# Row and column factors of the balancing chains in PSUM banks, logarithm and exponential issued in pairs, and every second output sum split between ScalarE and GpSimd

## The diff under test

1. The exponential of a tick writes its 128x64 result into a PSUM bank (`uv_at`, by the table `PLACE`) instead of a tile in SBUF, and the product reads it there: chain 0 in bank 1, chains 1 and 2 in banks 6 and 7 during attention slots, in banks 2 and 3 during output slots, chain 3 in bank 2 from slot 20 on. To free these banks, both parities of group share bank 0 (projection, query) and bank 2 (attention output, logits), the branch table has bank 3 alone, and from group 8 on the four score tiles are packed into banks 4 and 5 (`score_of`, `scores_of`). Output slots wait for the last product out of banks 6 and 7 before they write there.
2. On ACT the exponential of a chain comes right behind its logarithm.
3. In output slots, of the four pairs of a half, pairs 1 and 3 are no longer added by DVE: ACT copies the 128x512 PSUM bank into SBUF (`evict`), and POOL adds it to `x` (`add`). POOL's spreading of the next group is interleaved with these sums. DVE keeps pairs 0 and 2.

```diff
+def uv_bank(slot, c):
+    if slot < NGRP:
+        return (1, 6, 7, None)[c]
+    if c == 3 and slot < 20:
+        return None
+    return (None, 2, 3, 2)[c]
...
+        def held(half, j):
+            return soft[:, half, j - 1:j + 1, :].rearrange("p n c -> p (n c)")
+
+        def uv_at(c, n):
+            bank = PLACE[c, n]
+            return uv[c] if bank is None else ps[:, bank, 0:4 * CP]
...
             def xb(g, w):
-                    if body:
-                        pe.wait_ge(q_ok[u], body)
-                        pe.wait_ge(bt_ok[u], body)
+                    if g:
+                        pe.wait_ge(q_ok[1 - u], body + u)
+                        pe.wait_ge(bt_ok[1 - u], body + u)
...
-                        mm = pe.matmul(ps[32 * j:32 * j + 32, u, w * P:(w + 1) * P],
+                        mm = pe.matmul(ps[32 * j:32 * j + 32, 0, w * P:(w + 1) * P],
...
             def score(g):
-                for j in range(4):
-                    pe.matmul(ps[:, 4 + j, 0:H * T], btc[32 * j:32 * j + 32, u, 0:P],
+                for j in (0, 2, 1, 3) if g >= PACKED else range(4):
+                    if g >= PACKED and j == 1:
+                        pe.wait_ge(s_mm[u], 4 * body + 2)
+                    pe.matmul(score_of(g, j), btc[32 * j:32 * j + 32, u, 0:P],
...
             def attend(g):
-                if body:
-                    pe.wait_ge(ms_ok[u], body)
+                if g:
+                    pe.wait_ge(ms_ok[1 - u], body + u)
...
             def final(g, half):
-                            pe.wait_ge(f_ok[j], 2 * g + half)
+                            pe.wait_ge(f_ev[j // 2] if j % 2 else f_ok[j], 2 * g + half)
...
+            def last_weighed():
+                for c, bank in BORROWED:
+                    pe.wait_ge(k_w[c], weighed(last_in(c, bank) + 1))
             for k in range(2):
                 turn_u(0, k)
+            last_weighed()
...
             def k_recip(c, n, row):
-                act.activation(uv[c], (lrow if row else lcol)[c], ACT.Exp, scale=-1.0
+                act.activation(uv_at(c, n), (lrow if row else lcol)[c], ACT.Exp, scale=-1.0
...
             def ticks(slot, k, pts):
                 for turn in rounds(slot, k, pts):
                     for c, m in turn:
                         tick_first(c, m)
-                    for c, m in turn:
                         tick_last(c, m)
...
+            def evict(g, half, j):
+                act.wait_ge(f_mm[j], 2 * g + half + 1)
+                if g:
+                    act.wait_ge(f_ok[j], 2 * g + half - 1)
+                act.activation(held(half, j), ps[:, 4 + j, :], ACT.Copy).then_inc(f_ev[j // 2], 1)
...
                 for k in range(C_PTS):
+                    if k % 2 == 1:
+                        evict(g, k // 4, k % 4)
                     ticks(NGRP + g, k, C_PTS)
...
             def k_weigh(c, n, row):
-                                  bc(uv[c].rearrange("p (t j) -> p t j", j=4), 2,
+                                  bc(uv_at(c, n - 1).rearrange("p (t j) -> p t j", j=4), 2,
...
             for g in range(NGRP):
                 for k in range(C_PTS):
-                    add(g, k // 4, k % 4)
-                    ticks(NGRP + g, k, C_PTS)
+                    if g == 0 and k == 0:
+                        ticks(NGRP, 0, C_PTS)
+                    if k % 2 == 0:
+                        add(g, k // 4, k % 4)
+                    if g or k:
+                        ticks(NGRP + g, k, C_PTS)
...
+            def add(g, half, j):
+                pool.wait_ge(f_ev[j // 2], 2 * g + half + 1)
+                if half == 0:
+                    pool.wait_ge(x_in[2 * u + j // 2], 16 * (NBODY + body + 1))
+                v = xt[:, u, j, half * 512:(half + 1) * 512]
+                pool.tensor_tensor(v, v, held(half, j), ALU.add).then_inc(f_ok[j], 1)
...
             for g in range(NGRP):
-                if g % 4 == 0:
-                    pool.wait_ge(d_ok[g // 4], 2)
-                for j in range(4):
-                    spread_u2(g, j)
-                if g + 1 < NGRP:
-                    attn_rows(g + 1)
+                if g == 0:
+                    pool.wait_ge(d_ok[0], 2)
+                    for j in range(4):
+                        spread_u2(0, j)
+                if g + 1 < NGRP and (g + 1) % 4 == 0:
+                    pool.wait_ge(d_ok[(g + 1) // 4], 2)
+                for half in range(2):
+                    if g + 1 < NGRP:
+                        spread_u2(g + 1, 2 * half)
+                        spread_u2(g + 1, 2 * half + 1)
+                    add(g, half, 1)
+                    if g + 1 < NGRP and half:
+                        attn_rows(g + 1)
+                    add(g, half, 3)
```

More of the change, by code:

```diff
@@ L52 @@
 A_PTS, C_PTS = 12, 8
+PACKED = 8
 BRANCH = [0] * 4 + [1] * 4 + [2] * 6 + [0] * 2
@@ L69, in rounds, with uv_places, last_in, weighed @@
         yield [(c, n0 + r) for c, n0, n1 in todo if n0 + r < n1]
+def uv_bank(slot, c):
[4 more added lines that the diff above has]
+    return (None, 2, 3, 2)[c]
+def uv_places():
+    place = {}
+    for slot in range(2 * NGRP):
+        pts = A_PTS if slot < NGRP else C_PTS
+        for k in range(pts):
+            for turn in rounds(slot, k, pts):
+                for c, m in turn:
+                    if m == 3 or 4 <= m < 52:
+                        place[c, m - 3] = uv_bank(slot, c)
+                    elif m == 54 or 55 <= m < 103:
+                        place[c, m - 4] = uv_bank(slot, c)
+    return place
+PLACE = uv_places()
+BORROWED = ((1, 6), (2, 7))
+def last_in(c, bank):
+    return max(n for n in range(2 * HALF) if PLACE.get((c, n)) == bank)
+def weighed(n):
+    return n if n < HALF else n - 1
 def program(nc, io):
@@ L201, in program @@
         s_mm = sem("s_mm", 2); s_abs = sem("s_abs", 2); s_e = sem("s_e", 2); s_ln = sem("s_ln", 2)
-        s_min = sem("s_min", 2); s_exp = sem("s_exp", 2); p_ok = sem("p_ok", 2); p_ok2 = sem("p_ok2", 2)
+        s_min = sem("s_min", 2); s_exp = sem("s_exp", 2); p_ok = sem("p_ok", 2)
         o_mm = sem("o_mm", 2); obd_ok = sem("obd_ok", 2); oc_ok = sem("oc_ok", 2)
@@ L214, in program, with score_of, scores_of @@
         u_ok = sem("u_ok", 2); ut_mm = sem("ut_mm", 2); ut_ok = sem("ut_ok", 2)
-        f_mm = sem("f_mm", 4); f_ok = sem("f_ok", 4); out_ok = sem("out_ok", 4)
+        f_mm = sem("f_mm", 4); f_ok = sem("f_ok", 4); f_ev = sem("f_ev", 2); out_ok = sem("out_ok", 4)
         def bc(ap, axis, shape):
             return ap.unsqueeze(axis).broadcast_to(shape)
+        def score_of(g, j):
+            return ps[:, 4 + j // 2, H * T * (j % 2):H * T * (j % 2 + 1)] if g >= PACKED \
+                else ps[:, 4 + j, 0:H * T]
+        def scores_of(g, k):
+            return ps[:, 4 + k, :].rearrange("p (j c) -> p j c", j=2) if g >= PACKED \
+                else ps[:, 4 + 2 * k:6 + 2 * k, 0:H * T]
+        def held(half, j):
[3 more added lines that the diff above has]
+            return uv[c] if bank is None else ps[:, bank, 0:4 * CP]
         def doubles(s):
@@ L419, in l_table, with branch @@
                 mm.then_inc(tl_t, 1)
-            def branch(d, u):
+            def branch(d):
                 g, j0 = d // 2, 2 * (d % 2)
@@ L427, in branch @@
                         c = 2 * j + k
-                        mm = pe.matmul(ps[:, 2 + u, (j - j0) * HD:(j - j0 + 1) * HD],
+                        mm = pe.matmul(ps[:, 3, (j - j0) * HD:(j - j0 + 1) * HD],
                                        a2_tab[:, c * D + g * P:c * D + (g + 1) * P],
@@ L457, in turn @@
                 pe.wait_ge(bn_ok[u], 2 * body + 2)
-                pe.transpose(ps[:, u, 256:384], btc[:, u, 0:P], ident)
+                pe.transpose(ps[:, 0, 256:384], btc[:, u, 0:P], ident)
             def query(g):
@@ L464, in query @@
                 for h in range(H):
-                    mm = pe.matmul(ps[:, u, h * T:(h + 1) * T], mbd[:, u, h, :],
+                    mm = pe.matmul(ps[:, 0, h * T:(h + 1) * T], mbd[:, u, h, :],
                                    btc[:, u, P:P + T], start=True, stop=True)
@@ L483, in attend @@
                 u, body = g % 2, g // 2
-                pe.wait_ge(p_ok[u], body + 1)
-                pe.wait_ge(p_ok2[u], body + 1)
+                pe.wait_ge(p_ok[u], 2 * body + 2)
                 pe.wait_ge(bt_ok[u], body + 1)
-                if body:
-                    pe.wait_ge(ms_ok[u], body)
+                if g:
+                    pe.wait_ge(ms_ok[1 - u], body + u)
                 else:
@@ L491, in attend @@
                     pe.wait_ge(tl_ev2, 4)
-                if doubles(g):
-                    pe.wait_ge(tw_ev, doubles(g))
                 for j in range(4):
-                    pe.matmul(ps[32 * j:32 * j + 32, 2 + u, 0:H * T],
+                    pe.matmul(ps[32 * j:32 * j + 32, 2, 0:H * T],
                               bn1[:, u, 32 * j:32 * j + 32], prob[:, u, j, :], start=True,
@@ L504, in cross @@
                 for h in range(H):
```

(50 more changed lines are left out.)

## The computation

```python
Bx = einsum('bni,bri->bnr', x, B1[id1]);  c = einsum('bnr,bor->bno', Bx, A1[id1])
Q, K, V = c * q_bind, c * k_bind, c * v_bind            # per head, 4 heads of 256
x = x + where(causal, sigmoid(4 * scale * Q @ K.T), 0) @ V
h = einsum('bnr,bor->bno', einsum('bni,bri->bnr', x, B2[id2]), A2[id2])
n = h * rsqrt(mean(h * h) + eps)
Z = ((n @ W_res.T).reshape(B, T, 4, 4) + H_res_base) / tau
for _ in range(50):                                       # u, v start at zero
    u = -logsumexp(Z + v[..., None, :], axis=-1)
    v = -logsumexp(Z + u[..., :, None], axis=-2)
H_res = g * exp(Z + u[..., :, None] + v[..., None, :]) + (1 - g) * I
H_pre, H_post = softmax(n @ W_pre.T + b), softmax(n @ W_post.T + b)
x = x + H_res @ streams(h) + H_post * ((H_pre @ streams(h)) @ W_branch)
```

## The kernel as it stood

| | before |
|---|---|
| time, median of 3 runs | 781.88 us (781.67 to 783.19) |
| profiled execution: its own time / span | 781.15 us / 779.4 us |
| PE busy | 524.9 us (67%) |
| DVE busy | 518.1 us (66%) |
| ACT busy | 315.9 us (41%) |
| POOL busy | 205.3 us (26%) |

### One profiled run, no edit

One profiled execution on the slowest core, in us unless ns is written; L12 is line 12 of the kernel. 1 busy time (PEld: TensorE's weight loads), 2 busy tenths in 40 slices (PEclk: granted clock), 3 DMA queues, 4 the chain that ended last, 5 costly groups with the idle time before them and its releaser, 6 DMA issues.

```text
span 779.4 us, 15032 instructions
## 1 busy us (share of the span) xinstructions
PE 524.9 (67%) x5260; PEld 364.0 (47%) x5260; DVE 518.1 (66%) x1218; ACT 315.9 (41%) x1120; POOL 205.3 (26%) x212
## 2 busy tenths in 40 slices
PE   4295577777756656734533477676878789889896
PEld 3274465555545544523421244343544455456553
DVE  5100233666677687687788769999999899994332
ACT  0032154355554456455465424354344444341110
POOL 0110366333320331230210432311321333344430
PEclk9787589766667666857575586757797789999999
DMA  7977539848342553533363004564668679999997
GB/s 289 360 293 247 165 85 307 281 137 261 130 136 64 182 178 90 198 136 92 116 221 129 27 28 154 171 234 167 228 235 296 209 275 339 314 337 339 408 381 290
DMA packets 92047, 166.19 MB, mean 213 GB/s; under 512 B 12406, under 2 KB 62339, under 8 KB 90883
## 3 DMA queue, kind: packets, MB, share of 16 engines
q1 hardware_dynamic: 86850, 146.70, 54.5%
q0 software_dynamic: 3840, 9.77, 4.0%
q10 hardware_dynamic: 1280, 8.75, 2.8%
HBM read 124.62 MB, written 44.76 MB: 217 GB/s over the span
## 4 chain that ended last, share of the span: by engine, by line
issue 32%; DVE 31%; PE 13%; POOL 10%; DMA 5%; SPq 4%; ACT 4%; DVEq 0%; POOLq 0%; ACTq 0%
DVE zone L1016 13%; DVE zone L1023 8%; DVE xt L1175 6%; PE ps L585 4%; PE ps L593 2%; DMA cbuf<-tab_t 2%; PE ps L388 2%; POOL m_g L1189 2%; POOL mbd L1198 2%; POOL c_g L1189 2%; POOL lg_g L1189 2%; ACT zone L721 2%; SPq L312 1%; SPq L251 1%; ACT zone L725 1%
## 5 line engine op out<-in xcount | busy, mean ns | idle before, releaser
L1016 DVE TENSOR_TENSOR zone<-zone 128x256 f32<-128x256 f32 x388 | 191.6, 523 | 66.2 <-ACT zone L725 65.1
L721 ACT ACTIVATE zone<-zone 128x64 f32<-128x64 f32 x396 | 100.1, 256 | 247.6 <-DVE zone L1023 237.9
L585 PE MATMUL ps<-cbuf 128*64 128x256 f32 x1024 | 150.9, 440 | 59.6 <-DVE xt L1175 23.4
L1023 DVE TENSOR_REDUCE zone<-zone 128x64 f32<-128x256 f32 x388 | 148.3, 413 | 4.0
L585 PEld LDWEIGHTS ps<-cbuf 128*64 128x64 f32 x1024 | 77.8, 156 | 118.7 <-issue 63.8
L1175 DVE TENSOR_TENSOR xt<-xt,ps 128x512 f32<-128x512 f32 x128 | 85.3, 680 | 51.6 <-PE ps L593 38.8
L1288 POOL TENSOR_TENSOR ubuf<-d_all,u_all 128x512 f32<-128x512 f32 x64 | 68.8, 1099 | 128.4 <-PE ps L563 105.6
L1229 POOL TENSOR_TENSOR prob<-prob,con 128x512 f32<-128x512 f32 x16 | 20.8, 1297 | 277.6 <-ACT prob L705 277.6
L725 ACT ACTIVATE zone<-zone 128x64 f32<-128x64 f32 x392 | 82.0, 245 | 3.8
L593 PE MATMUL ps<-av,obd 32*128 32x256 f32 x512 | 82.3, 444 | 0.0
L448 PE MATMUL ps<-xt,bt 128*32 128x128 f32 x2048 | 73.8, 312 | 12.1 <-issue 12.1
(11 more groups left out here) (126 smaller groups left out, 588.3 us busy)
## 6 DMA issues: line engine op xcount, KB each, us to landing
xt<-in_x SPq DMA_DIRECT2D x32, 1024.0 KB, 7.4
xt<-in_xrow SPq DMA_DIRECT2D x32, 1024.0 KB, 8.0
out<-xt SPq DMA_DIRECT2D x32, 1024.0 KB, 5.4
bt<-in_bx SPq DMA_DIRECT2D x256, 64.0 KB
cbuf<-tab_t SPq DMA_DIRECT2D x128, 128.0 KB, 3.1
zone<-in_b2g ACTq DMA_DIRECT2D x2, 2048.0 KB, 10.0
cbuf<-in_a2c ACTq DMA_DIRECT2D x4, 1024.0 KB, 11.0
tab_t<-av SPq DMA_DIRECT2D x8, 512.0 KB
```

What stands on the lines that cost most here:

```text
L585: pe.matmul(ps[64 * q:64 * q + 64, 4 + j, h * HD:(h + 1) * HD], ut[:, u, j, n * P + 64 * q:n * P + 64 * q + 64], t2[:, u, 2 * j + q, :], s ...
L721: act.activation((lrow if row else lcol)[c], small[c], ACT.Ln).then_inc(k_ln[c], 1)
L1016: dve.tensor_tensor(t4(c), (kr if row else kc)[c] .rearrange("p (t i j) -> p t i j", i=4, j=4), bc(uv[c].rearrange("p (t j) -> p t j", j=4 ...
L1023: dve.tensor_reduce(s4(c), t4(c), AX, ALU.add).then_inc(k_sum[c], 1)
```

## A guess before measuring

DVE was taken as the bound from 470 to 690 us, a PE and DMA floor of 15.5 us a slot behind it. 782 less 38 (output slots) less 13 (other slots) gave 731 us, range 712 to 755 us.

## Timing with the edit

New time over old: 1.103, so slower.

| | before | after |
|---|---|---|
| time, median of 4 runs | 782.54 us (781.67 to 784.72) | 862.0 us (859.8 to 868.02) |
| ratio, 95% interval | 1 | 1.103 (1.099 to 1.108) |
| profiled execution: its own time / span | 781.15 / 779.4 us | 868.02 / 866.2 us |
| PE, DVE, ACT, POOL busy | 524.9, 518.1, 315.9, 205.3 us | 552.9, 449.5, 359.0, 280.9 us |

The kernel became 10% slower. DVE lost 69 us of work as intended, and the time still went up by 79 us. Ratios leave out runs that lie over 1.5% above the fastest of the same kernel: of the seven runs of the kernel before that stand beside the experiments (774.22 to 789.52 us) four are left, with a median of 777.7 us.

The account below looks back on a forecast made before the run.

Parts of the forecast that it names:

- the new work on ScalarE and GpSimd: Output slots: 64 copies of 0.58 us on ACT, 64 sums of about 1.1 us on POOL, some 7 us a slot.
- GpSimd's in-order queue: Output slots: sums between spreads hold up PE and stores by 3 us a slot; about 795 us; slower at 0.05.
- Products out of PSUM: Output slots, 470 to 690 us: products with one PSUM operand are not held; 171 at 0.41 us give back 26 us.
- products and pairing: Output slots, 470 to 690 us: unheld products give 26 us, pairing removes about 6 us of waiting for the exponential.
- The 13 us of the attention slots: Slots outside the stretch: 11 us from 217 products and a little of their 49 us of waiting.
- Half of the sums off VectorE: Output slots, 470 to 690 us: 38 sums at 0.65 us leave DVE, 25 us, of which two thirds count.
- such a floor: Last 5.5 output slots, behind 690 us, no chain running: about 15.5 us each, taken as the floor of PE and DMA.

## Afterwards

### Why the prediction was wrong

**The main cause.** The measured loss, from 782.5 to 862.0 us, comes from the place of one call in GpSimd's program. The call that builds the next group's block-diagonal tile and starts the gather of its attention rows stood a group ahead of its use; the change put it behind GpSimd's new sum of the current group's second half. TensorE then waited for that gather before the first half of 15 groups, 118.1 us in all, 7.9 us a slot on average, and behind such a wait ran its next 16 matmuls at about half pace (3.68 us instead of 1.95 us). With this call alone moved ahead of the sums, the changed kernel took 752.6 us; with the gather alone made late in the kernel before, that took 852.6 us (one run) instead of 777.7 us. The two runs bracket the cause from both sides: one takes the loss out of the changed kernel, the other puts most of it into the old one.

**The step that failed.** The prediction priced the new work on ScalarE and GpSimd as some 7 us a slot on engines that are under half busy, and so at nothing. The price was about right (a copy took 0.59 us for 0.58 us, a GpSimd sum 1.27 us for 1.1 us) and GpSimd stayed at 32% busy. Free time was not the question: GpSimd takes its work in program order, and its sums waited 233.0 us for ScalarE's copies; whatever stands behind them waits too. And the sums wait for the end of the very group that the gather should run ahead of. The diff showed the moved call; the sum did not follow it to what waits for it.

**The case on the other side.** The prediction named GpSimd's in-order queue as the way to end slower, but expected it through late spreads and stores, at 3 us a slot and with products still held up: 795 us, at a chance of 0.05 (3 us over 16 slots are 48 us; how that comes to 795 us it does not say). The queue was the right place. What it delayed was a gather of 4.3 to 6.7 us from issue to landing, which nothing hid.

**Products out of PSUM.** The prediction read the long products as held up while GpSimd works on SBUF, and expected 0.41 us each with one operand in PSUM. That held: 417 ns on average in the changed kernel and 424 ns for the longest of 353, although GpSimd was busy for 76 us more. The 35 products of the same kernel that still read both operands from SBUF averaged 470 ns and reached 1.03 us, and with the chains in SBUF and the split alone all averaged 538 ns. The 2.97 us product of the kernel before, from 502.70 us on, lies over two spreads of GpSimd:

```profile
503.31 2.07 POOL L1288 TENSOR_TENSOR ubuf<-d_all,u_all 128x512 f32<-128x512 f32 x2
```

It is no single case: from 440 to 720 us that trace has 30 entries of one to three products that take over 0.2 us longer than the usual 0.42, 0.76 and 1.09 us, and each of them overlaps a GpSimd operation on SBUF. The Trainium skill, "SBUF — State Buffer", section "Who interferes with whom", states that a VectorE instruction with two SBUF inputs contends with a GpSimd instruction that reads SBUF, and one with at most one SBUF input, outside the two-port modes, does not; the trace agrees, 523 ns against 417 ns.

**The total of the chains' part.** With the chains in PSUM and the logarithm and exponential paired, and all sums on VectorE, the kernel took 753.5 us, ratio 0.966 (0.957 to 0.975). The prediction had products and pairing at about 32 us of VectorE time in the output slots, of which it counted two thirds, 21 us, and 13 us in the others. The whole part was worth about 3.4%, near 26 us, so its size was fair. The 13 us of the attention slots did not come: in the traces with the old attention slots the first gather of the output slots was issued at 441.6, 444.0 and 448.4 us, in those with the new ones at 440.1, 442.2 and 445.5 us, some 2 us earlier in the mean. From 140 to 440 us VectorE was busy for 220.6 of 300 us before and for 210.7 us with the chains' part alone: it was not full there, and the freed time became waiting.

**Half of the sums off VectorE.** The prediction counted 25 us for 38 sums and kept two thirds of it. The runs show no gain: 752.6 us (746.95 to 754.98) with the split and the early gather, 753.5 us (749.25 to 757.46) without the split; alone the split cost 1.2% (0.3 to 2.1%). From 470 to 690 us the sums fell from 60.0 to 31.9 us, while the products' waits for the exponential rose from 9.8 to 25.3 us and the sums' waits, most of them for TensorE, from 8.1 to 16.9 us. So VectorE's sums had partly filled time in which the chain was in ScalarE anyway. In the last slots VectorE no longer set the pace in either kernel: the gathers of the last groups follow each other every 14.6 us with the split (614.50 to 716.65 us, seven slots) and every 14.5 us without it (635.39 to 722.14 us, six slots), and from 660 to 700 us TensorE was busy for 38.14 and 37.11 of 40 us at a DMA share of 1.04 and 1.02. The prediction knew such a floor, 15.5 us a slot, but still counted two thirds of the saving. Whether the copies that now stand in ScalarE's order ahead of the logarithms add to that wait was not run apart.

So with the gather ahead of the sums the change comes to 752.6 us, just inside the range of 712 to 755 us. Beside the kernel before that is a gain of 3.2%, near 25 us, where 51 us were forecast. The missing 26 us are the two terms that did not come, 13 us and about 17 us, less some 5 us by which products and pairing gave more than was counted.

### What to carry to other kernels

When work with a wait is put into an in-order engine, list what comes behind it in that engine's program, above all DMA issues that prefetch, and ask which wait now stands ahead of each; a low busy share says nothing about it. A prefetch should be issued at the first point where its buffer is free, ahead of any operation that waits for the current group. And before counting moved work as a gain, ask whether the engine it leaves was waiting anyway: on a dependent chain the freed time can come back as idle time, as here.

### What the runs showed of the hardware

A gap on TensorE cost more than its length. In the changed kernel, around one of the late gathers, PE's timeline reads (start us, us, what, idle before):

```profile
798.86 3.68 PE L635 MATMUL ps<-cbuf 128*64 128x256 f32 x16 [6.42 <-DMA av<-tab_av,idx]
802.48 1.69 PE L643 MATMUL ps<-av,obd 32*128 32x256 f32 x8
804.10 1.95 PE L635 MATMUL ps<-cbuf 128*64 128x256 f32 x16
805.98 1.13 PE L643 MATMUL ps<-av,obd 32*128 32x256 f32 x8
```

The stretches of core 0 show (window, length, PE and PEld busy and count, the other engines, granted clock, DMA share, GB/s) first the end of the gap, then the 16 matmuls behind it, then the next group of matmuls:

```profile
796.00:798.80 2.80, 0.00 (x0) 0.00 (x0) 0.00 (x0) 0.00 (x0) 0.98 (x1) 0.65 0.88 350
798.90:802.40 3.50, 3.50 (x16) 1.88 (x16) 0.00 (x0) 0.00 (x0) 0.00 (x0) 0.50 1.01 358
804.20:807.00 2.80, 2.80 (x24) 1.64 (x24) 0.69 (x1) 0.60 (x1) 1.27 (x1) 1.00 0.95 353
```

The granted clock was at its lower level (0.50, 1.2 of 2.4 GHz) behind 6.42 us of idle time, and the 16 matmuls took 3.68 us instead of the 1.95 us of an unbroken stretch; then it was back at 1.00. With the attention matmuls behind them (1.69 instead of 1.13 us) that is 2.3 us in this slot on top of the wait.

An exponential of 128x64 that writes to PSUM took 228 ns and one that writes to SBUF 257 ns, in the same kernel. The Trainium skill, "ScalarE: Activation LUTs", section "Step-by-step: what each stage is for", notes that ScalarE to PSUM is the faster way; the trace agrees, by 29 ns. (In the kernel before, where the exponentials of a round follow one another, all write to SBUF and took 245 ns.)
